# Decoder layer: self-attention and the context's key/value projection as one stage instead of two

**Profile.** One profiled execution on the slowest core, in us unless ns is written; L12 is line 12 of the kernel. 1 busy time (PEld: TensorE's weight loads), 2 busy tenths in 40 slices (PEclk: granted clock), 3 DMA queues, 4 the chain that ended last, 5 costly groups with the idle time before them and its releaser, 6 DMA issues. The chain is left out here.

```text
span 2072.1 us, 36664 instructions
## 1 busy us (share of the span) xinstructions
PE 1823.2 (88%) x12128; PEld 1373.3 (66%) x12128; DVE 1354.1 (65%) x2171; ACT 1133.4 (55%) x2779; POOL 874.4 (42%) x734
## 2 busy tenths in 40 slices
PE   4767677767799977999999999999999969999998
PEld 3556565655577756777777777777777745555555
DVE  6698896979454545554655555555556657877886
ACT  2556464555244435665656555666555546666664
POOL 0544342433022214454444445454444415666664
PEclk8868787785799989999999999999999979999999
DMA  6000000000333231020101111111110021111102
GB/s 206 1 2 2 2 1 2 1 1 2 100 129 106 92 122 31 16 67 10 56 25 45 36 40 40 40 40 30 40 40 21 11 82 42 42 41 41 41 0 81
DMA packets 80906, 89.55 MB, mean 43 GB/s; under 512 B 10800, under 2 KB 55984, under 8 KB 80688
## 3 DMA queue, kind: packets, MB, share of 16 engines
q1 hardware_dynamic: 75824, 86.85, 13.2%
q10 hardware_dynamic: 4992, 1.49, 0.3%
HBM read 67.34 MB, written 20.97 MB: 43 GB/s over the span
## 5 line engine op out<-in xcount | busy, mean ns | idle before, releaser
L1324 ACT ACTIVATE pr_x<-psX,mx_x 128x64 f32<-128x64 f32 x512 | 152.8, 325 | 220.7 <-DVE mx_x L1397 220.7
L1365 POOL TENSOR_TENSOR pr_x<-pr_x,rinv_x 128x512 f32<-128x512 f32 x64 | 66.8, 1043 | 402.2 <-DVE rinv_x L1403 402.2
L114 PE MATMUL psX<-xtx_h,wq_h 128*128 128x512 f32 x512 | 213.4, 417 | 3.9 <-issue 3.9
L114 PE MATMUL psX<-wo_h,ot_h 128*128 128x512 f32 x512 | 205.9, 402 | 0.0
L1356 POOL TENSOR_TENSOR swx<-swx,sinx 128x512 f32<-128x512 f32 x128 | 173.3, 1354 | 74.5 <-ACT swx L1307 73.2
L116 PE MATMUL psX<-xtx_h,wq_l 128*128 128x512 f32 x512 | 201.4, 393 | 0.0
L115 PE MATMUL psX<-xtx_l,wq_h 128*128 128x512 f32 x512 | 201.2, 393 | 0.0
L115 PE MATMUL psX<-wo_l,ot_h 128*128 128x512 f32 x512 | 200.0, 391 | 0.0
L116 PE MATMUL psX<-wo_h,ot_l 128*128 128x512 f32 x512 | 199.4, 390 | 0.0
L1359 POOL TENSOR_TENSOR t1x<-t1x,swx 128x512 f32<-128x512 f32 x128 | 179.8, 1405 | 19.1 <-POOL swx L1356 1.7
L1591 PE MATMUL psF<-xtf_h,wgu 128*128 128x512 f16 x448 | 173.3, 387 | 7.4 <-issue 2.8
(11 more groups left out here) (201 smaller groups left out, 5357.2 us busy)
## 6 DMA issues: line engine op xcount, KB each, us to landing
v_scratch<-v_out SPq DMA_DIRECT2D x32, 256.0 KB, 2.2
k_scratch<-k_out SPq DMA_DIRECT2D x32, 256.0 KB, 2.5
stage_x<-in_wq SPq DMA_DIRECT2D x32, 256.0 KB, 2.7
k_x<-k_scratch SPq DMA_DIRECT2D x32, 256.0 KB, 3.4
v_x<-v_scratch SPq DMA_DIRECT2D x32, 256.0 KB, 3.4
stage_x<-in_wo SPq DMA_DIRECT2D x32, 256.0 KB, 2.6
x_res<-in_x SPq DMA_DIRECT2D x4, 1024.0 KB, 13.6
ctx_in<-in_ctx SPq DMA_DIRECT2D x16, 256.0 KB, 3.5
```

The costliest lines, as they stand in the source:

```text
L114: nc.tensor.matmul(out, wh, xh, start=first, stop=False)
L1324: last = nc.scalar.activation(pr[:, o:o + S], psS[n][:, c * S:(c + 1) * S], ACT.Exp, bias=mx[:, n * 8 + c:n * 8 + c + 1], accum_out=sums[: ...
```

**Starting point.**

| what | before |
|---|---|
| time, median of 3 runs | 2073.36 us (2071.73 to 2073.73) |
| profiled execution | 2073.91 us, span 2072.1 us |
| mean granted TensorE clock | 0.922 |
| PE busy / DVE / ACT / POOL | 1823.2 / 1354.1 / 1133.4 / 874.4 us |
| PE, share of the span | 88% |
| span in 40 slices of 51.8 us, PE | `4767677767799977999999999999999969999998` |
| the same, DVE | `6698896979454545554655555555556657877886` |
| the same, ACT | `2556464555244435665656555666555546666664` |
| the same, granted clock | `8868787785799989999999999999999979999999` |

**Computes.**

```python
# self-attention; x is (32, 64, 512), normalised first
qkv = jnp.einsum('bsh,oh->bso', hidden_states, w_qkv) + b_qkv
qkv = qkv.reshape(B, S, N_KV, Q_PER_KV + 2, HEAD_DIM)      # 8, 4 + 2, 16
q = qkv[:, :, :, :Q_PER_KV].reshape(B, S, N_HEADS, HEAD_DIM)
k = qkv[:, :, :, Q_PER_KV]
v = qkv[:, :, :, Q_PER_KV + 1]
q = _rope(q, cos, sin)
k = _rope(k, cos, sin)
k = jnp.repeat(k, Q_PER_KV, axis=2)
v = jnp.repeat(v, Q_PER_KV, axis=2)
scores = jnp.einsum('bqhd,bkhd->bhqk', q, k) * SM_SCALE
scores = jnp.where(mask[None, None], scores, jnp.finfo(scores.dtype).min)   # causal
probs = jax.nn.softmax(scores, axis=-1)
ctx = jnp.einsum('bhqk,bkhd->bqhd', probs, v).reshape(B, S, HIDDEN)
out = jnp.einsum('bsh,oh->bso', ctx, w_dense) + b_dense
...
# cross-attention: key and value are both the context, untouched by self-attention
q = (query @ Wq).reshape(nb, q_len, H, D).transpose(0, 2, 1, 3)       # 32 heads of 128
k = (key @ Wk).reshape(nb, q_len, KVH, D).transpose(0, 2, 1, 3)       # 8 heads of 128
v = (value @ Wv).reshape(nb, q_len, KVH, D).transpose(0, 2, 1, 3)
q = q * cos + _rotate_half(q) * sin
k = k * cos + _rotate_half(k) * sin
...
x = x + _L0_attn_ref(_layernorm(x, axis=-1), ...)
x = x + _L0_xattn_ref(_layernorm(x, axis=-1), ctx_4096, ctx_4096, pos_BxS2, mask_BxSxS2_ik0, ...)
x = x + _L0_ffn_ref(_layernorm(x, axis=-1), ...)
return x
```

**Change tried.** The two stages become one function with one list of steps. The context's transposes (`ct`), its eight key products (`ck`) and eight value products (`cv`) are put at fixed steps of the self-attention turn, up to two a step. Within a step each queue first does the leftovers of the step before (`..._out`: leaving PSUM, rotation, splits), then scores, turning and products. To make room in memory, the context weights are no longer kept: 16 chunks of 256 KB are loaded and split in each of the four turns, and the rotary tables of the context lie in HBM and are read by turn. Product banks are three instead of two, the bank for turned probabilities is one instead of two. In self-attention the eight projections become five (four of queries, one of keys for all heads, spread to the query layout by DMA through HBM), the query masks are applied to whole projections with `qm_h` on ScalarE and `qm_l` on VectorE, the causal mask is one bf16 product added into the score bank, and softmax subtracts the maximum as a bias of eight small exponentials on even units, and on VectorE on odd ones.

```diff
-            NCH = 15
+            NCH = 12
...
+                for a, (tab, done) in enumerate(((cos_s, cosd), (sin_s, sind))):
+                    sp.wait_ge(done.sem, done.at(0, GROUPS - 1))
+                    sp.dma_start(cscr[:, a, :], tab[:, :]).then_inc(cs_out.sem, 16)
...
-        self_attention(nc, at, io, locals())
-        cross_keys_values(nc, at, io, locals())
+        self_attention_and_keys_values(nc, at, io, locals())
         ffn_rstd = Rstd(nc, outer, locals(), "f_ln")
         cross_attention(nc, at, io, locals())
         feed_forward(nc, at, io, out, locals())
...
-        psQ, psS, psP, psO = ps[0:2], ps[2:4], ps[4:6], ps[6:8]
...
+        psQ, psS, psP, psO = ps[0:3], ps[3:5], ps[5], ps[6:8]
...
-        UNITS, FIRST = 16, 5
-        LN, LN_T, LN_LO = (5, 5, 6, 7), (6, 6, 7, 8), (7, 7, 8, 9)
-        PROJ = (10, 11, 11, 13, 14, 15, 17, 18)
-        V, V_TURN = 9, 17
+        UNITS, FIRST = 16, 6
...
+        LN, LN_T = (-10, -10, -9, -8), (-10, -9, -8, -7)
+        PROJ = (-6, -5, -3, 2, 5)
+        SPREAD = (-3, -1, 3, 7)
+        V, V_TURN = (-6,), (0,)
+        CT = (0, 1, 3, 5)
+        KEY = (6, 7, 8, 9, 12, 13, 14, 15)
+        VALUE = (5, 6, 7, 8, 11, 12, 14, 15)
+        SPLIT = (1, 2, 3, 4, 5, 6, 7, 8, 9, 9, 10, 10, 11, 12, 13, 14)
+        CHUNK = [("v", 0, k) for k in range(KT)] + [("k", n) for n in range(4)]
+        CHUNK += [("v", 1, k) for k in range(KT)] + [("k", n) for n in range(4, 8)]
         steps = []
...
+            unit("softmax", 0)
+            put("ln", LN)
+            put("krope", KEY, 2)
+            put("rope_hi", PROJ, 2)
+            put("rope_lo", PROJ, 3)
+            put("w", SPLIT)
+            unit("dense_out", 17, 4)
+            put("lnT_out", LN_T, 1)
+            put("ct_out", CT, 1)
             unit("turn", 1)
-            unit("fill", -1)
-            unit("split_pT", 2)
             unit("pv", 2)
-            unit("softmax", 0)
-            if s == V_TURN:
-                steps.append(("v_turn", 0, 1))
             unit("score", -1)
-            unit("mask", -2)
-            steps += [("rope_lo", n, 1) for n in range(8) if PROJ[n] + 2 == s]
-            if s == V:
-                steps.append(("v", 0, 1))
-            if s == V + 1:
-                steps.append(("v32", 0, 1))
-            steps += [("lnT", n, 1) for n in range(4) if LN_T[n] == s]
-            steps += [("rope", n, 1) for n in range(8) if PROJ[n] + 1 == s]
+            unit("norm", 3, 8, 2)
+            put("v_turn_out", V_TURN, 1)
+            put("cv_out", VALUE, 1)
+            put("ck_out", KEY, 1)
+            put("v_out", V, 1)
+            put("proj_out", PROJ, 1)
+            unit("y_out", 18, 4)
+            put("spread", SPREAD)
+            put("cs", (1,))
             unit("dense", 16, 4)
-            steps += [("ln", n, 1) for n in range(4) if LN[n] == s]
-            steps += [("ln_lo", n, 1) for n in range(4) if LN_LO[n] == s]
+            put("lnT", LN_T)
+            put("ct", CT)
+            put("ct_next", (1, 2, 6, 6))
+            put("v_turn", V_TURN)
+            put("cv", VALUE)
+            put("ck", KEY)
+            put("v", V)
+            put("proj", PROJ)
             unit("y", 17, 4)
-            steps += [("proj", n, 1) for n in range(8) if PROJ[n] == s]
+        USES = ("lnT", "v", "v_turn", "proj", "dense", "y", "ct", "ck", "cv")
+        uses = [x for x in steps if x[0] in USES]
+        assert len(uses) % 3 == 0 and all(ahead == 1 for _, _, ahead in uses[-3:]), (len(uses), uses[-3:])
         def turn_steps(i):
...
-                if n >= 0:
...
-                return [(s_t1.sem, s_t1.at(self.turn + 1, -1)), (s_cl.sem, s_cl.at(self.turn, -1)),
-                        (s_xr.sem, s_xr.at(self.turn, -1))]
-        def program(eng, step):
+                n, turn = uses.index(use) - 3, self.turn
+                while n >= 0 and uses[n] not in self.run:
+                    n -= 3
+                if n < 0:
+                    n, turn = max(k for k in range(len(uses)) if k % 3 == n % 3), turn - 1
+                kind, event, ahead = uses[n]
+                signal, event = readers(kind, event)
+                return signal.sem, signal.at(turn + ahead, event)
...
+                if kind == "w":
+                    if n + 2 < 16 or not last:
+                        sp.wait_ge(w_lo.sem, w_lo.at(i, n))
+                        settle(sp, m)
+                        load_chunk((n + 2) % 16)
...
+                if kind == "spread":
+                    if n == 0:
+                        sp.wait_ge(s_kl.sem, s_kl.at(i, 0))
+                        sp.wait_ge(s_ka[0].sem, s_ka[0].at(i - 1, 1))
+                        sp.wait_ge(s_ka[1].sem, s_ka[1].at(i - 1, 1))
+                        settle(sp, m)
+                        sp.dma_start(rscr[:, :], kc[:, :]).then_inc(s_kd.sem, 16)
+                        sp.wait_ge(s_kd.sem, s_kd.at(i, 0))
+                    sp.wait_ge(s_S.sem, s_S.at(i, 4 * n - 5))
+                    settle(sp, m)
+                    dst = ka[:, n % 2 * 2 * GT:(n % 2 + 1) * 2 * GT]
+                    for quad in range(2):
+                        for half in range(2):
+                            c, o = n // 2 * 64 + half * 32 + (2 * n + quad) % 4 * 8, quad * 64 + half * 32
+                            src = rscr[c:c + 8, :].rearrange("(x d) t -> x d t", x=1).to_broadcast([HPG, 8, 2 * GT])
+                            sp.dma_start(dst[o:o + 32, :], src).then_inc(s_ka[n % 2].sem, 16)
...
+            program(sp, step)
+            sp.wait_ge(s_qp.sem, s_qp.at(GROUPS - 1, 4))
+            for a, tab in enumerate((cosx, sinx)):
...
                 if kind == "proj":
+                    pe.wait_ge(s_xl.sem, s_xl.at(i, 3))
...
-                        c = k * 1024 + (n % 2) * 512 + (n // 2) * P
...
                 if kind == "score":
-                    j, u, g, ring = n // 4, n // 2 % 2, n % 2, n // 2 % 2
-                    pe.wait_ge(s_qmh.sem, s_qmh.at(i, n))
-                    pe.wait_ge(s_qml.sem, s_qml.at(i, n))
+                    j, u, g = n // 4, n // 2 % 2, n % 2
+                    rows = slice(g * 64, (g + 1) * 64)
                     if n % 4 == 0:
-                        pe.wait_ge(s_rl.sem, s_rl.at(i, 2 * j + 1))
-                    pe.wait_ge(s_pred.sem, s_pred.back(i, n, 2))
+                        pe.wait_ge(s_ql.sem, s_ql.at(i, j))
+                        pe.wait_ge(s_ka[j % 2].sem, s_ka[j % 2].at(i, j // 2))
+                    if g == 0:
+                        pe.wait_ge(s_exp.sem, s_exp.back(i, n, 2))
+                    else:
+                        pe.wait_ge(s_sub.sem, s_sub.back(i, n // 2, 1))
+                    cm = m["causal_b"][:, :].rearrange("p (c k) -> p c k", c=1).to_broadcast([P, 8, S])
+                    nc.tensor.matmul(psS[g][:, :], m["ident_b"][:, :], cm, start=True, stop=False)
                     for t in range(2):
                         for hp in range(2):
                             for b in range(2):
-                                q = ring * 2048 + (t * 2 + b) * 512 + (4 * g + 2 * hp) * S
-                                kk = j * GT + (2 * u + t) * P + b * S
-                                last = split3(nc, psS[n % 2][:, COL(t, hp, b):COL(t, hp, b) + S],
-                                              qm_h[:, q:q + P], qm_l[:, q:q + P],
-                                              r16["ka_h"][:, kk:kk + S], r16["ka_l"][:, kk:kk + S], True, True)
+                                q = j % 2 * 2048 + ((2 * u + t) * 2 + b) * HPG * S + 2 * hp * S
+                                kk = j % 2 * 2 * GT + (2 * u + t) * P + b * S
+                                last = split3(nc, psS[g][:, COL(t, hp, b):COL(t, hp, b) + S],
+                                              qm_h[rows, q:q + P], qm_l[rows, q:q + P],
+                                              ka[rows, kk:kk + S], ka[rows, kk + GT:kk + GT + S],
+                                              False, (t, hp, b) == (1, 1, 1))
                     last.then_inc(s_S.sem, 1)
...
+                if kind == "ck":
+                    pe.wait_ge(w_lo.sem, w_lo.at(i, CHUNK.index(("k", n))))
+                    pe.wait_ge(x_cl.sem, x_cl.at(i, 3))
+                    for k in range(KT):
+                        c = (n % 2 * KT + k) * P
+                        last = split3(nc, bank[use][:, :], cwk_h[:, c:c + P], cwk_l[:, c:c + P],
+                                      cx_h[:, k * GT:(k + 1) * GT], cx_l[:, k * GT:(k + 1) * GT], k == 0, k == KT - 1)
+                    last.then_inc(k_p.sem, 1)
...
+                if kind == "proj_out":
                     act.wait_ge(s_qp.sem, s_qp.at(i, n))
-                    act.wait_ge(s_r.sem, s_r.back(i, n, 2))
+                    act.wait_ge(s_r.sem, s_r.at(i, (-5, -1, 1, 2, 3)[n]))
+                    o = (n == 0) * GT
+                    for r in range(4):
+                        last = nc.scalar.activation(sw[32 * r:32 * r + 32, o:o + GT],
...
```

(207 more changed lines are left out.)

558 lines of the change are left out of this document (191 added, 367 removed).

**Estimate beforehand.** The prediction took TensorE, with 108 us of work, to bind each merged turn, and allowed 117 us for queues. Sum: 2073 - 203 + 4 x (117 - 114) = 1882, small terms near zero: 1880 us, range 1845 to 1930.

**Outcome.** New time over old: 0.9544, so faster.

The kernel takes 1978.08 us (median of 4 runs, 1974.42 to 1984.56) against 2073.55 us before: ratio 0.9544, 95% interval 0.9515 to 0.9573. It is 95 us faster; the prediction was 1880 us, with 1845 to 1930 as its range. The profiled execution's span is 1982.8 us, 89 us less than before; it is the slowest of the four.

The account below looks back on a forecast made before the run.

Parts of the forecast that it names:

- A stage of 203 us: Separate key/value stage before: TensorE alone at full clock, about 547 to 750 us, to be taken off the path.
- TensorE's 108 us: Merged self-attention turn: TensorE's work after fewer projections, plus context products, mask products and transposes, sums to 108 us and binds.
- The 117: Merged turn: in-order queues with one to three banks won't reach 108 us, so 117 us was taken.
- forecast for ScalarE (83): ScalarE in a merged turn: had 60 us, loses 32 of low masks, gains exponentials, high masks, context work: about 83.
- the forecast for VectorE (70): VectorE in a merged turn: about 92 us, less masks (about 40) and predicated copies (12), plus 31 gained: near 70.
- the low query masks: VectorE in a merged turn: 16 low masks, counted with other gained operations at about 0.7 us each.
- The clock was to rise to near full: TensorE in a merged turn: asked for work over 90% of the time, its clock should rise from 0.81 to near full.
- The old turn was taken as 114 us: Self-attention before: 56 of a turn's 64 high query masks run in 100 us, so a turn lasts about 114 us.
- the 3 us of the forecast's sum: Growth of each of the four turns in the forecast: 117 less 114 us.
- the small terms that were put near zero: Outside the turns: fewer setup chunks, later norm statistics and a longer lead-in, near zero together.
- a busy VectorE (80 of 100 us): Self-attention before: not bound by TensorE; VectorE busy 80 of 100 us, TensorE 74, at clock 0.81.
- The feared case: Merged turn: TensorE waits each step for leftovers, clock falls to 0.5, turn 168 us, kernel 2086 us; slower had chance 0.04.

**Why the prediction was right in its direction and wrong in its size.**

**The main cause of the gain: the key/value products ran where TensorE had been waiting or at low clock.** A stage of 203 us was taken off the path, and its work inside the self-attention turns costs 117 us: the merged kernel takes 1978.1 us, the same kernel without any work on the context 1861.5 us. A self-attention turn before had TensorE idle for 34.5 of 120 us and granted 0.78 of full clock. With the products in it, a turn of 141.5 us has 17 us idle and a clock of 0.90. The forecast of a faster kernel through this was right.

**The step that failed: TensorE's 108 us would bind the turn, and queues would add 9 us, making 117.** The turn is 141.5 us. TensorE's work was sized within 7 us: at a clock of 0.98, with the other engines' share of the context made short, a turn shows 115 us of it. The 117 failed because something else binds in much of the turn. With 11 of 12 matmuls left out of each context product, 40 us a turn, the kernel took 1982.1 us, no less than with them.

**What binds there is the leftovers in the in-order queues.** A product bank comes free only after ScalarE's or VectorE's operation on it, mostly after both, and each stands behind masks, splits and exponentials of its step. With all of TensorE's matmuls kept, leaving out the weight loads and splits brought the kernel from 1978.1 to 1950.3 us, and cutting the leftovers of the key and value products to 64 of 512 columns, on ScalarE, VectorE and GpSimd, brought it to 1913.0 us and the turn to 122.5 us. These 65 us are two thirds of the miss of 98. ScalarE was busy 82 of 141.5 us and VectorE 79, as forecast for ScalarE (83) and 9 us over the forecast for VectorE (70), so the busy shares, 58% and 56%, did not show it: the cost is in the chain of waits, not in the sum of any one engine. Which of the engines' leftovers weighs most, the runs don't show.

**One term was mis-sized through an overlap: the low query masks.** They were taken at 0.7 us each. The 16 of 64 that began while GpSimd was at work took 1.75 to 1.79 us, and a burst of four beside two of GpSimd's operations took 4.8 us where one beside none takes 2.7. By these times it makes 2 us of the 3.2 us wait behind such a burst, though no run takes this overlap away alone.

**The clock was to rise to near full, and rose to 0.90.** In the kernel after, 10% of 141.5 us, at most 14 us a turn, is lost to the lower level (1.2 in place of 2.4 GHz), near the 17 us of idle time. The wait of 3.2 us for a bank came in a step of 13.9 us where 7.6 us is the undisturbed length, so the step lost about as much again; its granted clock was 0.75, against 1.00 in the undisturbed step. The Trainium skill, TensorE: Matmul & The Clock Gate, section "A second HAM failure mode: psum-queue depth-cycling", tells of a kernel that cycles through PSUM banks, whose short idle times between groups of matmuls let the clock swing between its two levels and cost throughput. This trace agrees: idle times of 1 to 3 us at bank releases, and 0.90.

**Smaller steps, two of which offset each other.** The old turn was taken as 114 us, from a stretch of 100 us that held 56 of 64 masks; between equal units it is 120 us. So each turn grew by 21 us, not by the 24 that lie between 141.5 and the forecast 117, and against the 3 us of the forecast's sum that is 73 us over four turns. The rest of the miss is in the small terms that were put near zero: in the profiled execution the first unit comes 5 us later, the stage ends 7 us later after its last unit, and the 63 steps between them grew by 102 us, 17 more than four times 21.3, mostly in the first turn. Together these are 29 us. The old turn was also read as one with a busy VectorE (80 of 100 us); the rewritten self-attention alone has 63 us of VectorE work a turn in place of 99.5, and its turn is 112.7 us, only 7.5 less, so VectorE's load alone had not set it. The rewriting alone is worth about 9 us of the 95, from one run.

**The feared case** was that TensorE waits at every step, the clock halves for much of the turn, and the kernel takes 2086 us. Its mechanism is there, at 24 us a turn over the forecast where it needed 51, and the clock was 0.90 of full and not near one half.

**Was it the order within a step?** Only a little. With the masks moved behind the releases of the banks the kernel took 1965.6 us, 12 us less: the 3.2 us wait went, and a 4.1 us wait came up elsewhere, since the same masks then delayed the next unit's softmax.

**What stays open.** With full leftovers, thinning the products also let the clock fall from 0.90 to 0.69. In a pair of steps where TensorE had been busy throughout, the thinned kernel took 10.0 us in place of 15.3; in the pair around the 3.2 us wait 21.9 in place of 21.6; in the pair after that 19.1 in place of 12.4, at a clock of 0.50 in place of 1.00 and with 7.9 us of idle time in place of 1.1. So TensorE does set some steps, the leftovers set others, and the lower clock took back part of what thinning saved; how much over the turn, these runs don't part. With short leftovers at the lower clock of 0.77 the same thinning gained 27 us in all. Of the 29 us that the context costs in a middle turn, taken away in this order, 8 go with the weight loads and splits, 11 with the wide leftovers, 3 with TensorE's matmuls, and 7 with what was left in every such run (transposes, narrow leftovers, one matmul a product); of the 117 us of the whole kernel these are 28, 37, 27 and 25. A fourth product bank was not tried.

**What to carry to other kernels.**

When work is merged into a stage where its engine waits, what has to be priced first is what the merged work brings to the other, in-order queues. Here, with the other engines' leftovers short, 40 us of matmuls a turn cost 3 us in a middle turn and 7 us a turn over the whole kernel. About 20 us of ScalarE's operations, with 11 of VectorE's and 36 of GpSimd's that belong to the same leftovers and splits, cost 19. To find what binds when no engine is over 90% busy, thin one engine's work and see whether the time follows, step by step as well as in the sum, with an eye on the clock. Measure the turn between equal events before a difference of turns is multiplied.

**What the runs showed of the hardware.**

The low masks, a VectorE operation with both inputs in SBUF, have two durations (all 64 of the kernel after; min, median, max in ns):

```profile
L921 DVE SCALAR_TENSOR_TENSOR qm_l<-t1a,small,qm_h x64: 737/747/1794, 85.3 to 584.1; 128x512 f16<-128x512 f32 x64
```

What decides is which engine began first. Of the 64, the 16 that began while a GpSimd operation was under way took 1.75 to 1.79 us; the other 48 took 0.74 to 0.75, also four that a GpSimd operation joined 0.02 us after their start. In this stretch of the timeline the first two masks each began 0.05 us after one of GpSimd's operations (349.25 and 350.96 us) and took 1.79 us each, which makes the burst of four 4.8 us long and not 2.7:

```profile
349.25 1.29 POOL L865 TENSOR_TENSOR wkx_l<-w_raw,wkx_h 128x512 fp32r<-128x512 f32 x1 [1.42 <-ACT wkx_h L817]
349.29 4.83 DVE L921 SCALAR_TENSOR_TENSOR qm_l<-t1a,small,qm_h 128x512 f16<-128x512 f32 x4
350.96 1.29 POOL L870 TENSOR_TENSOR swk<-swk,csx 128x512 f32<-128x512 f32 x1 [0.42 <-ACT swk L829]
```

The mean of all 64 is 1.0 us. The Trainium skill, SBUF — State Buffer, section "Who interferes with whom", says that a VectorE instruction with two SBUF inputs contends with a GpSimd instruction that reads SBUF, through a shared read interface. This trace agrees, with 1.75 to 1.79 us beside such an operation and 0.75 alone. GpSimd's splits of the weights, put into the same steps, are among these neighbours: without them the mean of the 64 masks is 0.84 us, and with GpSimd's rotation of the keys narrow as well it is 0.75.
